# Gated cross-attention and table-coded FFN: spread queries from ScalarE, GpSimd's own ramp on chunks 11 to 16

### What does this kernel compute?

```python
# x (16,112,512), ctx (16,375,512), 16 heads of 32; all float32
x = x + tanh(g_xattn) * xattn(layernorm(x), ctx, mask)
x = x + tanh(g_ffn)   * ffn(layernorm(x))

# xattn: q = hs@Wq.T+bq ; k, v likewise from ctx
#   scores = clip(q.k/sqrt(32), -50, 50), masked ; probs = softmax / (sum + 1e-8)
#   delta = clip(res_scale,0,0.3) * (probs@v @ Wo.T + bo) ; layernorm(delta)*gamma + beta
# ffn: every weight is lut[idx], a table of 16 floats and int indices
#   h = silu(x @ gate.T) * (x @ up.T)     # 512 -> 1376
#   out = h @ down.T                      # 1376 -> 512
```

### What does the change do?

`OWN` becomes chunks 11 to 16: GpSimd makes ramp 0 of all six. `k01`, `k03` and `hs1` are copied out of PSUM by VectorE. The queries no longer pass through `q_t` and DMAs: ScalarE writes each query tile from PSUM twice, into the two column halves of `q_blk`, with a scale per partition of 1 or 0 (`sides`) and a bias scaled alike (`bq_side`), which GpSimd prepares in place of clearing `q_blk`. Scores then wait for their own query tile alone. `ORDER` and the tables of places are new. The loads of gamma, beta, bo and wo wait only for `q3`, which now stands behind `s03`.

```diff
-OWN = (12, 14, 16)
+OWN = (11, 12, 13, 14, 15, 16)
 ORDER = (
-    "k00 k01 k02 k03 hs0 hs1 q0 q1 q2 q3 v00 v01 s00 s01 v02 k10 k11 pv00 s02 s03 k12 pv01 s04 v10 s05 pv02 "
-    "v11 pv03 s10 o0 s11 v12 s12 k13 pv10 s13 pv11 xn0 s14 s15 f0 pv12 f1 pv13 f2 d0 f3 o1 d1 f4 d2 d3 f5 xn1 "
+    "k00 k01 k02 k03 hs0 hs1 q0 q1 s00 v00 s01 q2 v01 v02 k10 pv00 s02 k11 s03 q3 pv01 s04 v10 s05 pv02 k12 "
+    "v11 pv03 s10 o0 s11 v12 s12 k13 pv10 s13 pv11 xn0 s14 s15 f0 pv12 f1 pv13 f2 o1 d0 f3 d1 f4 d2 f5 d3 xn1 "
     "d4 d5").split()
 ...
-POOL_AT = {"small": 3, "load2": 6, "root": 7, ... "affine": 23, "load6":
-    23, "beta0": 23, "beta1": 23, "load7": 30, "ln00": 36, "ln01": 36, "load8": 37, "ln02": 37, "ln03": 37,
-    "load9": 44, "ln10": 45, "ln11": 45, "ln12": 46, "ln13": 46}
+POOL_AT = {"bq": 3, "small": 3, "load2": 7, "root": 7, ... "affine": 23,
+    "load6": 23, "beta0": 23, "beta1": 23, "load7": 32, "ln00": 35, "ln01": 35, "ln02": 37, "ln03": 37, "load8":
+    39, "load9": 50, "ln10": 51, "ln11": 51, "ln12": 52, "ln13": 52}
 ...
@@ sync
-                for m in range(KT):
-                    emptied(sp, f"q{m}")
-                sp.wait_ge(pool_set, 4)
-                for j in range(HG):
-                    rows = slice(j * HD, (j + 1) * HD)
-                    sp.dma_start(q_blk[rows, :, :, j % 2 * S:(j % 2 + 1) * S], q_t[rows, :, :, :]).then_inc(q_placed, 16)
+                emptied(sp, f"q{KT - 1}")
@@ tensor, scores
-                        pe.wait_ge(q_placed, 16 * HG)
+                        emptied(pe, f"q{(2 * i + 1) // TT}")
@@ scalar, queries
-                        nc.scalar.activation(q_t[:, m, :, :].rearrange("p b s -> p (b s)"), from_[:, 0:ROWS], ACT.Identity,
-                                             bias=bq[:, m:m + 1]).then_inc(freed_, 1)
+                        for side in range(2):
+                            mm = nc.scalar.activation(q_blk[:, m, :, side * S:(side + 1) * S],
+                                                      from_[:, 0:ROWS].rearrange("p (b s) -> p b s", b=B), ACT.Identity,
+                                                      scale=sides[:, side:side + 1], bias=bq_side[:, side, m:m + 1])
+                        mm.then_inc(freed_, 1)
@@ vector: copy_out, for k01, k03 and hs1
+                    if kind == "k":
+                        nc.vector.tensor_scalar(k_t[b][:, m, :], from_[:, 0:T], bk[:, m:m + 1], None, ALU.add).then_inc(freed_, 1)
+                    else:
+                        nc.vector.tensor_copy(hs_t[:, :, b, :], from_[:, 0:KT * S].rearrange("p (k s) -> p k s", k=KT))\
+                            .then_inc(freed_, 1)
@@ gpsimd
-                nc.gpsimd.memset(q_blk[:], 0.0).then_inc(pool_set, 1)
+                nc.gpsimd.memset(sides[:], 0.0).then_inc(sided, 1)
+                for j in range(HG):
+                    nc.gpsimd.memset(sides[j * HD:(j + 1) * HD, j % 2:j % 2 + 1], 1.0).then_inc(sided, 1)
+                ...
+                    for side in range(2):
+                        nc.gpsimd.tensor_scalar(bq_side[:, side, :], bq[:], sides[:, side:side + 1], 0.0, ALU.mult, ALU.add)\
+                            .then_inc(sided, 1)
```

More of the change, by code:

```diff
@@ L66 @@
 ORDER = (
-    "k00 k01 k02 k03 hs0 hs1 q0 q1 q2 q3 v00 v01 s00 s01 v02 k10 k11 pv00 s02 s03 k12 pv01 s04 v10 s05 pv02 "
-    "v11 pv03 s10 o0 s11 v12 s12 k13 pv10 s13 pv11 xn0 s14 s15 f0 pv12 f1 pv13 f2 d0 f3 o1 d1 f4 d2 d3 f5 xn1 "
+    "k00 k01 k02 k03 hs0 hs1 q0 q1 s00 v00 s01 q2 v01 v02 k10 pv00 s02 k11 s03 q3 pv01 s04 v10 s05 pv02 k12 "
+    "v11 pv03 s10 o0 s11 v12 s12 k13 pv10 s13 pv11 xn0 s14 s15 f0 pv12 f1 pv13 f2 o1 d0 f3 d1 f4 d2 f5 d3 xn1 "
     "d4 d5").split()
-ACT_AT = {"tanh": 10, "k00": 11, "k01": 11, "k02": 12, "hs0": 12, "k03": 12, "hs1": 12, "q0": 15, "q1": 16, "q2": 17,
[5 rows of a table removed]
-DVE_AT = {"stats": 7, "norm0": 9, "norm1": 9, "clip00": 23, "clip01": 24, "pv00": 29, "clip02": 30, "clip03": 31,
[6 rows of a table removed]
-POOL_AT = {"small": 3, "load2": 6, "root": 7, "consts": 7, "load3": 7, "load4": 7, "load5": 11, "affine": 23, "load6":
-    23, "beta0": 23, "beta1": 23, "load7": 30, "ln00": 36, "ln01": 36, "load8": 37, "ln02": 37, "ln03": 37,
-    "load9": 44, "ln10": 45, "ln11": 45, "ln12": 46, "ln13": 46}
+ACT_AT = {"k00": 11, "tanh": 11, "k02": 11, "hs0": 11, "q0": 15, "q1": 16, "s00": 16, "v00": 18, "s01": 18, "q2": 19,
[5 rows of a table added]
+DVE_AT = {"stats": 7, "norm0": 9, "norm1": 9, "k01": 9, "k03": 9, "hs1": 11, "clip00": 16, "clip01": 18, "pv00": 25,
[6 rows of a table added]
+POOL_AT = {"bq": 3, "small": 3, "load2": 7, "root": 7, "consts": 7, "load3": 7, "load4": 7, "load5": 11, "affine": 23,
+    "load6": 23, "beta0": 23, "beta1": 23, "load7": 32, "ln00": 35, "ln01": 35, "ln02": 37, "ln03": 37, "load8":
+    39, "load9": 50, "ln10": 51, "ln11": 51, "ln12": 52, "ln13": 52}
 def _plan():
@@ L199, in flamingo_kernel @@
         bq = sb("bq", [P, KT])
+        sides = sb("sides", [P, 2])
+        bq_side = sb("bq_side", [P, 2, KT])
         bk = sb("bk", [P, KT])
@@ L245, in flamingo_kernel @@
         bq_loaded = sem("bq_loaded")
+        sided = sem("sided")
         bk_loaded = sem("bk_loaded")
@@ L249, in flamingo_kernel @@
         idx_loaded = [sem(f"idx_loaded{i}") for i in range(SLOTS)]
-        q_placed = sem("q_placed")
         y_stored = sem("y_stored")
@@ L558, in copy_out @@
                         if m == 0:
-                            act.wait_ge(bq_loaded, 16)
-                        nc.scalar.activation(q_t[:, m, :, :].rearrange("p b s -> p (b s)"), from_[:, 0:ROWS], ACT.Identity,
-                                             bias=bq[:, m:m + 1]).then_inc(freed_, 1)
+                            act.wait_ge(sided, 1 + HG + 2)
+                        for side in range(2):
[3 more added lines that the diff above has]
+                        mm.then_inc(freed_, 1)
                     elif kind == "v":
@@ L682, in norm, with copy_out @@
                                             ALU.mult).then_inc(hs_done, 1)
+                def copy_out(name):
+                    from_, freed_ = bank[bank_of(name)], freed[bank_of(name)]
+                    done(dve, name)
+                    kind, args = parts_of(name)
+                    if kind == "k":
+                        b, m = args
+                        if m == 1:
+                            dve.wait_ge(bk_loaded, 16)
+                        nc.vector.tensor_scalar(k_t[b][:, m, :], from_[:, 0:T], bk[:, m:m + 1], None, ALU.add).then_inc(freed_, 1)
+                    else:
+                        b, = args
+                        nc.vector.tensor_copy(hs_t[:, :, b, :], from_[:, 0:KT * S].rearrange("p (k s) -> p k s", k=KT))\
+                            .then_inc(freed_, 1)
                 def evacuate(b, g):
@@ L764, in step @@
                         norm(*args)
+                    elif kind in ("k", "hs"):
+                        copy_out(name)
                     elif kind == "pv":
@@ L858, in first_root, with sides_of_bq @@
                     nc.gpsimd.tensor_tensor(rstd[:], var[:], neg_half[0:S, :], ALU.pow).then_inc(x_rstd, 1)
+                def sides_of_bq():
+                    pool.wait_ge(bq_loaded, 16)
+                    pool.wait_ge(sided, 1 + HG)
+                    for side in range(2):
+                        nc.gpsimd.tensor_scalar(bq_side[:, side, :], bq[:], sides[:, side:side + 1], 0.0, ALU.mult, ALU.add)\
+                            .then_inc(sided, 1)
                 def constants():
@@ L892, in step @@
                         load_small()
+                    elif kind == "bq":
+                        sides_of_bq()
                     elif kind == "consts":
@@ L914, in _ @@
                 nc.gpsimd.memset(ones_v[:], 1.0).then_inc(pool_set, 1)
-                nc.gpsimd.memset(q_blk[:], 0.0).then_inc(pool_set, 1)
+                nc.gpsimd.memset(sides[:], 0.0).then_inc(sided, 1)
+                pool.wait_ge(sided, 1)
+                for j in range(HG):
+                    nc.gpsimd.memset(sides[j * HD:(j + 1) * HD, j % 2:j % 2 + 1], 1.0).then_inc(sided, 1)
+                    pool.wait_ge(sided, 2 + j)
                 attend = paced(step, POOL_AT)
```

### What did one profiled run look like?

One profiled execution on the slowest core, in us unless ns is written; L12 is line 12 of the kernel. 1 busy time (PEld: TensorE's weight loads), 2 busy tenths in 40 slices (PEclk: granted clock), 3 DMA queues, 4 the chain that ended last, 5 costly groups with the idle time before them and its releaser, 6 DMA issues.

```text
span 177.1 us, 2677 instructions; the slowest of 8 cores (170.6 to 177.1 us)
## 1 busy us (share of the span) xinstructions
PE 149.1 (84%) x976; PEld 98.6 (56%) x976; DVE 139.6 (79%) x177; ACT 126.1 (71%) x154; POOL 81.3 (46%) x92
## 2 busy tenths in 40 slices
PE   0276969990999799939999969999969999999991
PEld 0133649630746564434346759865728878877550
DVE  3482846594296999999599998999999999999613
ACT  3253499793698998857658779769569999899310
POOL 6664733999955998099173799012410000000000
PEclk9996999997599999995799969999999999999999
DMA  3999999979306000600006000012000000000003
GB/s 61 124 163 264 411 211 217 170 115 285 160 6 117 0 4 0 117 4 0 0 0 116 5 0 4 0 12 52 0 0 0 0 4 0 0 0 6 0 0 104
DMA packets 5423, 12.09 MB, mean 68 GB/s; under 512 B 1889, under 2 KB 2785, under 8 KB 5026
## 3 DMA queue, kind: packets, MB, share of 16 engines
q0 software_dynamic: 1664, 4.27, 15.7%
q1 hardware_dynamic: 3746, 7.64, 15.3%
HBM read 15.25 MB, written 0.46 MB: 89 GB/s over the span
## 4 chain that ended last, share of the span: by engine, by line
PE 44%; DVE 25%; issue 11%; ACT 10%; DMA 7%; SPq 1%; DVEq 0%; ACTq 0%
DVE weights L634 18%; PE bank_pair L373 15%; PE bank_pair L506 8%; DMA ctx<-in_ctx 7%; PE bank_pair L434 6%; ACT ramp_ps L540 6%; PE bank_pair L385 5%; PE bank_pair L521 4%; PE bank_pair L465 3%; DVE prob L732 1%; PE bank_pair L451 1%; DVE inv_den L689 1%; ACT prob L577 1%; PE bank_pair L461 1%; ACT k_t L554 1%
## 5 line engine op out<-in xcount | busy, mean ns | idle before, releaser
L540 ACT ACTIVATE ramp_ps<-idx,shift,slope 128x1010 f32<-128x1010 uint16 (+2 forms) x87 | 96.5, 1121 | 28.1 <-DVE weights L634 20.0
L634 DVE SCALAR_TENSOR_TENSOR weights<-ramp_ps,height,weights 128x1010 f32<-128x1010 f32 (+2 forms) x87 | 100.1, 1171 | 17.4 <-POOL weights L811 9.7
L506 PEld LDWEIGHTS bank_pair<-hs_t,weights 128*128 128x128 f32 (+1 forms) x176 | 26.3, 188 | 6.3 <-issue 4.2
L506 PE MATMUL bank_pair<-hs_t,weights 128*128 128x112 f32 (+2 forms) x176 | 27.8, 311 | 0.5 <-DVE weights L634 0.3
L806 POOL TENSOR_SCALAR weights<-idx 128x1010 f32<-128x1010 uint16 (+2 forms) x18 | 17.4, 967 | 23.6 <-DMA idx<-in_idx 22.7
L385 PE MATMUL bank_pair<-ctx,wk 128*128 128x375 f32 x32 | 13.8, 595 | 10.5 <-DMA ctx<-in_ctx 10.5
L373 PE MATMUL bank_pair<-wv,ctx 128*125 128x512 f32 x48 | 22.6, 617 | 0.0
L811 POOL TENSOR_SCALAR weights<-weights,anchor 128x1010 f32<-128x1010 uint16 (+2 forms) x18 | 19.5, 1091 | 1.1 <-POOL weights L806 0.2
L577 ACT ACTIVATE prob<-bank_pair,mask_bias 125x448 f32<-125x448 f32 x24 | 13.8, 627 | 7.6 <-PE bank_pair L434 7.6
L385 PEld LDWEIGHTS bank_pair<-ctx,wk 128*128 128x128 f32 x32 | 7.5, 242 | 16.2 <-DMA ctx<-in_ctx 11.1
L521 PE MATMUL bank_pair<-weights,q_t 128*112 128x512 f32 (+1 forms) x32 | 15.4, 593 | 0.0
(11 more groups left out here) (91 smaller groups left out, 156.8 us busy)
## 6 DMA issues: line engine op xcount, KB each, us to landing
idx<-in_idx POOLq DMA_DIRECT2D x7, 505.0 KB, 7.8
wk<-in_wk SPq DMA_DIRECT2D x4, 256.0 KB, 9.0
wq<-in_wq SPq DMA_DIRECT2D x1, 1024.0 KB, 11.3
wv<-in_wv SPq DMA_DIRECT2D x1, 1024.0 KB, 15.7
wo<-in_wo SPq DMA_DIRECT2D x1, 1024.0 KB, 8.5
ctx<-in_ctx SPq DMA_DIRECT2D x4, 187.5 KB, 10.5
ctx<-in_ctx SPq DMA_DIRECT2D x1, 750.0 KB, 20.6
x<-in_x SPq DMA_DIRECT2D x1, 448.0 KB, 13.0
```

What stands on the lines that cost most here:

```text
L506: mm = nc.tensor.matmul(bank[part][0:w, first * S:ROWS], weights[:, at:at + w], xf_t[:, k, first:B, :].rearrange("p b s -> p (b s)"), star ...
L540: nc.scalar.activation(ramp_ps[at % 2][:, 0:width(n)], chunk_idx(n), ACT.Relu, bias=shift[:, k:k + 1], scale=slope[:, k:k + 1]).then_inc(r ...
L634: nc.vector.scalar_tensor_tensor(chunk_w(n), ramp_ps[at % 2][:, 0:width(n)], height[:, k:k + 1], chunk_w(n), ALU.min, ALU.subtract if k == ...
```

### How fast was the old version?

| | before |
|---|---|
| time, median of 3 | 187.3 us (187.27 to 187.9) |
| profiled execution: its own time | 179.01 us |
| profiled execution: span of the slowest core | 177.1 us |
| TensorE matmul busy | 149.1 us (84%) |
| VectorE busy | 139.6 us (79%) |
| ScalarE busy | 126.1 us (71%) |
| GpSimd busy | 81.3 us (46%) |
| chain that ended last | TensorE 44%, VectorE 25%, issue 11%, ScalarE 10%, DMA 7% |

### What was predicted before the run?

Bounds: TensorE's early 4.38 us idle before the first scores, then VectorE, nearly full from 56 us. Sum 3.5 + 2.2 - 1.5 = 4.2 us off, 187.3 to 183.1 us, range 179.8 to 186.9.

### Faster or slower?

New time over old: 1.051, so slower.

The changed kernel takes 188.88 us (median of 18 runs, 186.62 to 195.31), the kernel before 181.48 us (18 runs, 177.65 to 189.38). About half of these runs, and the 187.3 us that the prediction started from, are of a slower kind that both kernels show, in which one or both dies run longer at a lower granted clock; ratios and comparisons leave such runs and dies out, and then the medians are 188.4 us (11 runs) and 179.3 us (6 runs, 177.65 to 179.8). Their ratio is 1.051 with a 95% interval of 1.0463 to 1.0558: 5.1% slower, where 2.2% faster was forecast.

A forecast was written before the change was run, and what follows sets the result against it.

The forecast's parts named there:

- readiness should hold: GpSimd, 46% busy and preparing chunks well ahead of their merges, would still have them ready despite three more ramps; no time charged.
- The way to the other side: First normalization: six long GpSimd ramps delay the roots; two TensorE waits of about 3.8 us give 188.0 or more; slower 0.09.
- Three merges fewer: VectorE's nearly full stretch from 56 us on loses three merges of 1.17 us mean, 3.5 us shorter.
- 1.5 us of contention: Three more GpSimd ramps hit one or two short VectorE operations each, at up to 1 us; 1.5 us given back.
- The hole before the first scores: TensorE idles 4.38 us while four DMAs spread the queries; removing the spread gains half, 2.2 us.
- VectorE sets the pace: Reason for counting half the 4.38 us hole: VectorE, not TensorE, orders the middle of the kernel.

### Why was the prediction wrong?

The prediction was 183.1 us from 187.3, 4.2 us faster; the kernel became 5.1% slower (ratio 1.051, 1.0463 to 1.0558).

**The main cause is a wait that the sum had no term for.** SyncE loads gamma, beta, bo and wo only when the last query tile has left PSUM. The new order moves that tile from right after its siblings to behind the fourth scores. So the loads are issued at 58.5 instead of 36.6 us. GpSimd, which in these traces starts nothing that is written behind a waiting operation, stands 16.4 us before the scaling of gamma. Index loads, own ramps and the inverse root of the first normalization all stand behind it. VectorE waits 13.4 us for that root, TensorE 13.2 us for VectorE. With the loads waiting for the second query tile and all else as changed, the kernel took 177.21 us instead of 188.88, and the typical core 10.9 us less (173.2 instead of 184.1 us). The diff showed both the order and the gate; the prediction went through what the change does to busy times and didn't ask what else waits for the unit that moved.

**The step that failed: "readiness should hold".** The prediction took GpSimd, 46% busy, to be ahead with all that others need from it, and so put its lateness at nothing. For the chunks that was right: VectorE waited for a chunk's base only twice, for chunks 0 and 1, the second wait ending at 20.3 us; chunks 11 to 16, with GpSimd's own ramp, were never late. But GpSimd delivers more than chunks. The root it computes came 13.4 us late.

**The way to the other side had the right victim and the wrong cause.** It named late roots, from long ramps in a row, with two waits of 3.8 us, and gave all slower outcomes a chance of 0.09. (Two such waits added to its 183.1 us would be 190.7 us, not 188.0.) That the time landed near there confirms nothing of its cause. The ramps were innocent of most of it: with the loads early and the own ramps cut from six to three the kernel was 3.3 us slower (180.55 against 177.21), not faster. And in the kernel before, with its three own ramps, late loads alone gave a wait of 6.9 to 8.5 us for the root and spans 8.9 us longer (cores 4 to 7). What stood behind the ramps and the scaling was the root, as named; what made it late was the stand of 16.4 us.

**Three merges fewer, 3.5 us, less 1.5 us of contention.** The net of 2.0 us was too small. With the loads early, three own ramps more gave 3.3 us (177.21 against 180.55), 2.5 us for the typical core. The 1.17 us a merge is a mean over wide and half-wide merges; those that went are of 1.27 us, 3.8 us for three. The contention was there: the clips, the additions of a bias and the last steps of the normalizations, all short VectorE operations, take 19.0 us with six own ramps and 17.6 us with three (medians of the eight cores), 1.4 us more. That this is so near the 1.5 us estimated is partly luck, as the estimate counted meetings of 1 us at most, and two operations alone, the last steps of the two normalizations, make 2.0 us (3.4 against 1.4 us) while others met fewer. Of the 3.8 us, 0.5 us was lost on the way to the end on the slowest core and 1.3 us on the typical one.

**The hole before the first scores, 2.2 us.** Too small. With the spread by ScalarE, and no other part of the change, the first scores began 4.9 us earlier and the typical core finished 3.3 to 3.4 us earlier, the slowest 4.6 us (spans 172.5 and 177.1). So on the typical core three quarters of the 4.38 us hole reached the end, on the slowest all of it, and not half. The reason given, that VectorE sets the pace, overlooked that VectorE itself stood still for 4.87 us because of that same hole, until ScalarE had the first probabilities. VectorE's timeline in the kernel before:

```profile
47.03 0.67 DVE L732 TENSOR_SCALAR prob<-prob 125x896 f32<-125x896 f32 x1 [4.87 <-ACT prob L577]
```

**What stays open.** The changed kernel with early loads takes 177.21 us, the old order with the spread alone 174.21 us, though the former has three merges fewer. Those runs are from two sessions; in the same session as the 174.21 us the former, with the bias of the queries scaled later as well, takes 176.3 us. The loss lies behind the first output projection. From its statistics to the last merge the changed order needs 80.3 us, the old order 77.3 us (medians of the eight cores), though it has one merge fewer there (44 against 45). VectorE's last steps of the two normalizations take 3.4 instead of 1.1 us, and VectorE waits 4.2 instead of 1.7 us. Added up, these two (2.3 and 2.5 us) are about what is to be found, 3.0 us and a merge of 1.3; that is a sum and not a test. For the second batch element TensorE waits 3.24 us for the normalized rows, against 1.64 us, as the root stands behind a ramp operation of 3.65 us and VectorE's last step takes 2.46 us instead of 0.54. The same part was lost in the changed kernel itself: of its 9.65 us at the last merge (175.09 against 165.44) 5.7 are there at the first residual and 3.9 come behind it. Which places in the new tables cause these meetings and waits was not tried. The copies moved to VectorE run before 30 us and are not in this part.

### What carries over to other kernels?

When a unit of work moves in an order, list everything that waits for it, transfers first. A wait for "the last of a group" is cheap pacing while the group is together and a trap once one member is moved. Where an engine starts nothing behind a waiting operation, a wait costs what stands behind it: scaling gamma 1.3 us later still, but with the index load and the ramp ahead of it, took back 7.9 of the 11.7 us (181.01 instead of 188.88). Give loads a gate that the schedule can't move, and test a bundle of changes part by part, since here the smallest part alone (174.21 us) beat the bundle, repaired or not.

### What did the runs show of the hardware?

A short VectorE operation that meets a two-input addition of GpSimd can take more than four times as long; the longest case seen is the 4.10 us instead of 0.28 of a bias addition beside three such additions in a row. VectorE's timeline in the kernel with early loads, the same operation on the first and the second batch element:

```profile
88.94 0.96 DVE L739 TENSOR_SCALAR delta<-hs,mv_b,rs_b 112x512 f32<-112x512 f32 x1
...
124.75 2.46 DVE L739 TENSOR_SCALAR delta<-hs,mv_b,rs_b 112x512 f32<-112x512 f32 x1
```

GpSimd's timeline beside the second:

```profile
124.62 2.31 POOL L843 TENSOR_TENSOR weights<-weights,lone 128x1010 f32<-128x1010 f32 x1
```

In the kernel before the operation takes 0.54 us at 129.62. At 124.75 us it ends 0.28 us after GpSimd's addition, as if it had waited for it to finish. The prediction counted at most 1 us for such a meeting. The merges, which read one input from PSUM, don't stretch: two of them at 65.66 us take 2.43 us beside an addition at 65.34 us. The Trainium skill ("SBUF — State Buffer", section "Who interferes with whom") says that a VectorE operation in a mode with two ports and a GpSimd operation exclude each other for a whole instruction, the one issued first going first, and that tensor_scalar can enter such a mode. For the additions the trace agrees, with 2.46 us beside 0.54. For GpSimd's clamp of the ramp it doesn't:

```profile
88.51 3.66 POOL L841 TENSOR_SCALAR lone<-lone,height 128x1010 f32<-128x1010 f32 x1
```

This one began before VectorE's operation at 88.94 us and ran until 92.17 us, yet that operation took 0.96 us, 0.4 us more than the 0.55 us of the kernel before, and was not held to the end.

The long stand also cost TensorE clock. The changed kernel, in stretches (us; busy time of PE, PEld, DVE, ACT, POOL; then the granted clock, DMA share, GB/s):

```profile
98.00:104.00 6.00, 6.00 (x41) 3.22 (x44) 5.97 (x8) 1.88 (x3) 5.73 (x5) 0.57 0.00 0
104.00:110.00 6.00, 4.55 (x94) 3.44 (x88) 5.86 (x10) 5.67 (x8) 5.66 (x6) 1.00 0.44 77
```

After 13.15 us idle TensorE was granted 0.57 of full speed from 98 to 104 us, mostly the lower level of 1.2 GHz, and the projection of keys that it then did took 5.35 us. One of the same shape took 2.69 us at 46.67 us. Little of this reached the end: against the kernel with early loads the residual of the first batch element is written 11.45 us later and the last merge comes 12.04 us later (175.09 against 163.05), 0.6 us beyond the residual's delay (0.2 us by the medians of the eight cores).
